# Row gathers ahead of two low parts, the short chunk's parts made at chunk 2, and zeros queued before a small table load

### Which function is being tuned?

```python
logits = h @ router_w.T
probs = jax.nn.softmax(logits.astype(jnp.float32), axis=-1)
top_vals, top_idx = jax.lax.top_k(probs, K)                      # K = 4 of E = 16
top_vals = top_vals / jnp.maximum(top_vals.sum(-1, keepdims=True), 1e-09)
...
g = jnp.einsum('nh,ehi->eni', h, w_gate)
u = jnp.einsum('nh,ehi->eni', h, w_up)
y = jnp.einsum('eni,eih->enh', jax.nn.silu(g) * u, w_down)
routed = jnp.einsum('enh,ne->nh', y, comb)
shared = jax.nn.silu(h @ sh_gate) * (h @ sh_up) @ sh_down
sg = jax.nn.sigmoid(h @ sh_gate_w)
return (routed + sg * shared).reshape(orig)
```

### What does the change do?

The gathers of the first seven tiles go ahead of the low parts of the first two experts on GpSimd. The short chunk gets high-part buffers of its own, and all its parts are made at chunk 2, ahead of chunk 4's. The 4 MB of zeros for `picks` are queued before the load of `seg_row` rather than after it. The second and third pieces of zeros for `y` wait for four and eight transposed tiles. The transpose of tile 1 goes ahead of the short chunk's second down product. In chunks 1 to 3 ScalarE makes the next chunk's gate and up high parts ahead of its own `inner_hi` of half 0.

```diff
+    PARTS = (*range(SF - 1), SF, SF - 1)
...
+        with ExitStack() as early:
+            sb("ahead_short", [P, RING - 4, KD, P], at=early)
+            short_hi = sb("short_hi", [P, KD, P], F32R, at=early)
+            dn_short = sb("dn_short", [P, D], F32R, at=early)
...
+        def parts_by(f):
+            return PARTS.index(f) + 1
...
-            sp.wait_ge(segs_out, 16)
-            sp.dma_start(seg_row[:], seg_table.rearrange("(o c) v -> o c v", o=1)).then_inc(segs_in, 16)
-
             sp.wait_ge(zeros_done, 1)
             sp.dma_start(picks.rearrange("(p q) d -> p q d", p=P),
                          zeros[:].unsqueeze(1).to_broadcast([P, TILES, D])).then_inc(picks_clear, 16)
+            sp.wait_ge(segs_out, 16)
+            sp.dma_start(seg_row[:], seg_table.rearrange("(o c) v -> o c v", o=1)).then_inc(segs_in, 16)
+
             sp.wait_ge(up_ready, NH * SHARED)
             for c, (a, b) in enumerate(CLEAR):
+                if c:
+                    sp.wait_ge(tr_ready, TPH * c)
                 sp.dma_start(y[:, a:b, :], zeros[:].unsqueeze(1).to_broadcast([P, b - a, D])).then_inc(y_zero[c], 16)
...
             def chunk_gate_up(f):
-                if f == SF:
-                    pool.wait_ge(hot_done, NT)
-                pool.wait_ge(wgu_hi_done, f + 1)
+                pool.wait_ge(wgu_hi_done, parts_by(f))
...
-            for f in range(SHARED):
+            for f in PARTS:
                 chunk_gate_up(f)
                 chunk_down(f)
-            for e in range(LOW_EARLY):
-                down_low(e)
...
                 while gathered < gathers_by[v]:
                     gather(gathered)
                     gathered += 1
+                if v == 0:
+                    for e in range(LOW_EARLY):
+                        down_low(e)
                 if v + LOW_EARLY < E:
                     down_low(v + LOW_EARLY)
...
                 gate_half(f, 0, rows)
+                if f > 0 and parts:
+                    act.wait_ge(up_ready, unit_of(f, 0))
+                    high_gate_up(parts[0])
                 high_half(f, 0, rows)
...
+                if f == 2:
+                    gu, dn = shared_parts(SF)
+                    high_gate_up(gu)
+                    high_down_part(dn)
                 high_half(f, 1, rows)
...
             for f in range(SHARED):
-                chunk(f, shared_parts(f + 1) if f + 1 < SHARED else None, P if f < SF else SR)
+                chunk(f, shared_parts(f + 1) if f + 1 < SF else None, P if f < SF else SR)
...
             down(SF, 0, slot_of(SF), last=True, rows=SR)
             transpose_rows(0)
+            transpose_rows(1)
             down(SF, 1, slot_of(SF), last=True, rows=SR)
-            transpose_rows(1)
             gate_up_seg(0)
```

More of the change, by code:

```diff
@@ L391, in shared_parts @@
                 return gu, [(shared_d_lo[:, f, :], dn_hi[:, s, :], shared_d[:, f, :])]
-            gu = [(short_lo[:, :, g * SR:(g + 1) * SR], gu_hi[:, s, 0, :, g * SR:(g + 1) * SR],
+            gu = [(short_lo[:, :, g * SR:(g + 1) * SR], short_hi[:, :, g * SR:(g + 1) * SR],
                    shared_gu[:, g, :, SF * P:IS]) for g in range(2)]
-            return gu, [(shared_d_lo[0:SR, SF, :], dn_hi[0:SR, s, :], shared_d[0:SR, SF, :])]
+            return gu, [(shared_d_lo[0:SR, SF, :], dn_short[0:SR, :], shared_d[0:SR, SF, :])]
         def shared_out(n):
@@ L536, in chunk_down @@
             def chunk_down(f):
-                pool.wait_ge(wdn_hi_done, f + 1)
+                pool.wait_ge(wdn_hi_done, parts_by(f))
                 for lo, hi, raw in shared_parts(f)[1]:
@@ L625, in _, with high_gate_up @@
             nc.scalar.activation(gates_hl[:, :, 0:LG], gates_w[:], ACT.Copy).then_inc(gates_hi_done, 1)
-            def high_parts(gu, dn):
+            def high_gate_up(gu):
                 for _, dst, raw in gu:
@@ L631, in high_parts, with high_down_part @@
                 last.then_inc(wgu_hi_done, 1)
+            def high_down_part(dn):
                 for _, dst, raw in dn:
@@ L643, in _ @@
                     act.wait_ge(shared_in, 16 * 4)
-                    high_parts(*shared_parts(0))
+                    gu, dn = shared_parts(0)
+                    high_gate_up(gu)
+                    high_down_part(dn)
                 for o in range(KD):
@@ L755, in chunk @@
                         act.wait_ge(down_done, unit_of(f, 0))
-                    for _, dst, raw in dn:
-                        last = nc.scalar.activation(dst, raw, ACT.Copy)
-                    last.then_inc(wdn_hi_done, 1)
+                    high_down_part(parts[1])
+                if f == 2:
+                    gu, dn = shared_parts(SF)
+                    high_gate_up(gu)
+                    high_down_part(dn)
                 high_half(f, 1, rows)
@@ L1363, in gate_up @@
                 if t == 0:
-                    pe.wait_ge(wgu_lo_done, f + 1)
+                    pe.wait_ge(wgu_lo_done, parts_by(f))
                 def operands(g):
-                    return [(gu_hi[:, s, g, k, :],
+                    return [(short_hi[:, k, :] if short else gu_hi[:, s, g, k, :],
                              short_lo[:, k, :] if short else shared_gu_lo[:, g, k, f * P:(f + 1) * P],
@@ L1385, in down @@
                 if t == 0:
-                    pe.wait_ge(wdn_lo_done, f + 1)
+                    pe.wait_ge(wdn_lo_done, parts_by(f))
+                high = dn_short if f == SF else dn_hi[:, s, :]
                 groups = [(shared_out(t * TPH + j), slice(j * P, (j + 1) * P)) for j in range(TPH)]
@@ L1389, in down @@
                 for j, (dst, cols) in enumerate(groups):
-                    nc.tensor.matmul(dst, inner_hi[0:rows, t, cols], dn_hi[0:rows, s, :], start=first and j % 2 == 0,
+                    nc.tensor.matmul(dst, inner_hi[0:rows, t, cols], high[0:rows, :], start=first and j % 2 == 0,
                                      stop=False, skip_group_check=True)
@@ L1395, in down @@
                 for dst, cols in groups:
-                    mm = nc.tensor.matmul(dst, inner_lo[0:rows, t, cols], dn_hi[0:rows, s, :], start=False, stop=last,
+                    mm = nc.tensor.matmul(dst, inner_lo[0:rows, t, cols], high[0:rows, :], start=False, stop=last,
                                           skip_group_check=True)
```

### What does the profiler show before the change?

The page is one execution under the profiler, slowest core; times in us unless marked ns, Lnnn a source line. Parts: engine busy times, 40 slices in busy tenths (PEclk is TensorE's granted clock), DMA queues, the critical chain, the costliest instruction groups (busy, mean ns, idle before and its releaser), DMA issues.

```text
span 200.0 us, 4029 instructions
## 1 busy us (share of the span) xinstructions
PE 189.3 (95%) x1115; PEld 153.2 (77%) x1115; DVE 138.7 (69%) x402; ACT 105.5 (53%) x270; POOL 91.7 (46%) x117
## 2 busy tenths in 40 slices
PE   6899999999999989699999999999999999998990
PEld 6677779978888877477877787778777777777990
DVE  0467233687889988598998776646669756667684
ACT  2437668535264455687878775656545344534000
POOL 6000320153131097898898925777747554440000
PEclk9999999999999999999999999999999999999997
DMA  5999999999706978952123931445433122126992
GB/s 147 248 367 322 344 336 273 240 170 216 240 13 228 351 264 258 352 187 80 57 81 76 216 109 57 154 149 146 161 129 107 57 75 84 54 79 202 380 362 111
DMA packets 30656, 37.42 MB, mean 187 GB/s; under 512 B 4697, under 2 KB 26026, under 8 KB 30378
## 3 DMA queue, kind: packets, MB, share of 16 engines
q1 hardware_dynamic: 26130, 27.83, 46.8%
q0 software_dynamic: 3024, 8.98, 15.2%
q10 hardware_dynamic: 1480, 0.34, 0.8%
HBM read 22.97 MB, written 9.98 MB: 165 GB/s over the span
## 4 chain that ended last, share of the span: by engine, by line
PE 55%; SPq 16%; DMA 13%; DVE 8%; issue 4%; POOL 1%; ACT 1%; DVEq 1%; POOLq 0%
PE gate_ps L1484 27%; PE acc L1524 13%; DMA down_short<-in_L_ffn_w_down_dram 10%; SPq L445 10%; PE up_ps L1460 3%; DMA rows<-h_rows,slot_token 3%; DVE lane_hot L981 3%; PE acc L1494 2%; PE acc L1495 2%; SPq L449 2%; PE up_ps L1554 1%; DVE up_ps L919 1%; DVE inner_lo L926 1%; SPq L440 1%; PE gate_ps L1554 1%
## 5 line engine op out<-in xcount | busy, mean ns | idle before, releaser
L1484 PE MATMUL gate_ps<-routed_gu,hg 128*128 x188 | 63.4, 459 | 0.0
L1484 PEld LDWEIGHTS gate_ps<-routed_gu,hg 128*128 128x128 f32 x188 | 32.2, 190 | 10.0
L574 POOL DMA_INDIRECT picks<-y,slot_dest x28 | 28.6, 1022 | 24.0 <-DVE y L1137 21.6
L563 POOL DMA_INDIRECT rows<-h_rows,slot_token x32 | 31.8, 993 | 7.7 <-issue 6.8
L789 ACT ACTIVATE r_silu<-gate_ps 128x176 f32<-128x176 f32 x47 | 14.9, 318 | 28.8 <-PE gate_ps L1484 28.7
L1095 DVE TENSOR_TENSOR r_inner<-gate_ps,r_silu 128x112 f32<-128x112 f32 x47 | 12.8, 273 | 21.2 <-ACT r_silu L789 21.0
L1137 DVE SCALAR_TENSOR_TENSOR y<-acc,weights,y 128x256 f32 x47 | 22.5, 479 | 7.1 <-issue 3.4
L533 POOL TENSOR_TENSOR shared_gu_lo<-shared_gu,gu_hi 128x256 fp32r<-128x256 f32 x10 | 7.8, 802 | 39.6 <-ACT gu_hi L747 24.4
L727 ACT ACTIVATE hg<-hs 128x256 f32 x47 | 19.3, 411 | 2.8 <-ACT hs L708 0.7
L1105 DVE TENSOR_TENSOR innerT_lo<-acc,innerT_hi 128x256 fp32r<-128x256 f32 x47 | 19.4, 414 | 0.0
L796 ACT ACTIVATE innerT_hi<-acc 128x256 fp32r<-128x256 f32 x47 | 18.1, 385 | 1.1 <-PE acc L1495 1.1
(11 more groups left out here) (213 smaller groups left out, 437.2 us busy)
## 6 DMA issues: line engine op xcount, KB each, us to landing
picks<-zeros SPq DMA_DIRECT2D x1, 4096.0 KB, 13.9
pick_sb<-picks SPq DMA_DIRECT2D x7, 512.0 KB, 7.1
routed_gu<-in_L_ffn_w_gate_dram SPq DMA_DIRECT2D x8, 352.0 KB, 5.2
routed_gu<-in_L_ffn_w_up_dram SPq DMA_DIRECT2D x8, 352.0 KB, 6.0
down_short<-in_L_ffn_w_down_dram SPq DMA_DIRECT2D x2, 1024.0 KB, 20.4
y<-zeros SPq DMA_DIRECT2D x2, 1024.0 KB, 8.3
down_w<-in_L_ffn_w_down_dram SPq DMA_DIRECT2D x1, 1792.0 KB, 16.7
y<-zeros SPq DMA_DIRECT2D x12, 128.0 KB
```

The lines of the kernel that those rows point to most:

```text
L563: nc.gpsimd.indirect_dma_start(rows[:, t % ROWS, :], None, h_rows, bass.IndirectOffsetOnAxis(ap=slot_token[:, t:t + 1], axis=0)).then_inc( ...
L574: nc.gpsimd.indirect_dma_start(picks, bass.IndirectOffsetOnAxis(ap=slot_dest[:, t:t + 1], axis=0), y[:, t % RING, :], None).then_inc(sent[ ...
L1484: mm = nc.tensor.matmul(rgu_ps[b][:, 0:2 * I], hg[:, b, k, :], routed_gu[:, bass.ds(expert[v], 1), k, :].rearrange("p o c -> p (o c)"), st ...
```

### How fast was the old version?

| what | before |
|---|---|
| median of three runs | 203.48 us (202.52 to 203.59) |
| the profiled execution's own time | 201.86 us |
| its span | 200.0 us |
| PE busy | 189.3 us (95%) |
| DVE busy | 138.7 us (69%) |
| ACT busy | 105.5 us (53%) |
| POOL busy | 91.7 us (46%) |
| mean granted TensorE clock | 0.994 of full |
| PE share of the chain that ended last | 55% |
| idle time of PE ahead of `up_ps` L1460 (tile transposes), released by the gather of `rows` | 1.5 us |

### Faster or slower?

The kernel now needs 1.4% less time.

| what | before | after |
|---|---|---|
| median of four runs each, same chip | 203.0 us (202.51 to 203.59) | 200.4 us (199.69 to 200.48) |
| ratio after to before | | 0.9863, 95% interval 0.9821 to 0.9905 |
| the profiled execution's own time | 201.86 us | 199.69 us |
| its span | 200.0 us | 197.8 us |
| PE busy | 189.3 us | 188.9 us |

The account below looks back on a forecast made before the run. TensorE was taken as the bound, running without a gap to the last segment after its two stops. A gain of 1.6 us at the second segment plus 0.1 to 0.3 gave 203.48 - 1.7 = 201.8 us, range 200.3 to 204.0.

Parts of the forecast that it names:

- the wait for the gathered rows: TensorE's 1.53 us stop for tile 2's rows goes; the second segment then needs its copy `hg`, ended at 81.06 us.
- the low parts of two experts behind the gathers: On GpSimd, 1.43 us of low parts move behind the gathers; first gather 1.4 to 2.1 us ahead of 73.12.
- `hg` as a fixed floor: Second segment's first matmul, at 82.64 us, can't start before its copy `hg` ends at 81.06; gain 1.6 us.
- the 0.68 us wait for the short chunk's low parts: TensorE's stop before the segments goes, but mostly does not pass through VectorE, full around 72 to 76 us.
- the sum of 1.7 us: Whole gain: 1.6 us at the second segment, plus 0.1 to 0.3 from the earlier start and moved transpose.
- The zeros for `y`: Gather 2 took 6.24 us beside 2.5 MB of zeros; with 0.5 MB left, expected by about 78.5, not 82.3.
- The way to a slower kernel: `seg_row` queues behind 4 MB of zeros, lands about 76 us; time about 206 us; slower by over 0.5%: 0.14.

### Why was the prediction right about the direction and a third too small?

Forecast was a gain of 1.7 us, from 203.48 to 201.8 (200.3 to 204.0); measured were 2.6 us, from 203.0 to 200.4, at the lower edge of that range. At the start of the segments the forecast missed by more, 1.7 us against 3.1; part of that lead was lost again at the end.

**The main cause.** TensorE lost three waits ahead of the segments: 0.40 us at chunk 2 for GpSimd's low parts of that chunk, 0.68 us for the short chunk's low parts, and 1.53 us for the gathered rows of tile 2, 2.61 us in all, with one of 0.31 us for the segment's `hg` left. From there on it runs nearly without a gap, so the lead lasts: 3.09 us at the second segment and 2.79 at the closing sum, counted from the shared expert's first matmul. The waits make 2.30 of the 3.09 us; the rest lies in shorter pauses around them, as at the product that reads `lane_hot`.

**Right: the wait for the gathered rows goes, and what stays is the segment's copy of its tile.** It was forecast that TensorE would next wait for `hg`, and it does, for 0.31 us.

**Wrong in its reason: the low parts of two experts behind the gathers.** The prediction had the gathers start 1.4 to 2.1 us sooner because 1.43 us of low parts and the short chunk's parts moved out of their way. They started 2.4 us sooner (73.12 to 70.74), but not through the low parts: with these put back ahead of the gathers the kernel took 200.39 us, since GpSimd then makes them at 59.5 us, while it has nothing else to do. What had held GpSimd was its wait for the last `lane_hot`, with the short chunk's parts and all else in a row behind it. Of the 2.4 us, 1.05 come from the indices themselves, which were ready at 69.84 instead of 70.89 us, and the rest from GpSimd being free. Making the short chunk's parts early, without that wait, and changing nothing else, brought 203.34 to 201.66 us.

**A term left out: the edit on ScalarE.** The prediction priced the gathers, the short chunk and the zeros, and never the small edit by which ScalarE makes the next chunk's high parts ahead of its own `inner_hi`. That edit alone took the kernel before from 203.34 to 201.36 us (ratio 0.9894, interval 0.9862 to 0.9927). It takes the 0.40 us wait at chunk 2 away: undone in the kernel after, exactly this wait came back. The median then rose from 200.4 to 201.27 us, but the two intervals overlap. The edit also brings GpSimd's subtractions forward, yet by itself not off VectorE's `lane_hot` work: with it alone two groups of four still took 1.77 and 1.23 us, where one took 2.29 before and each takes 0.73 undisturbed. They are clear of it in the kernel with all parts.

**The step that failed: `hg` as a fixed floor.** The sum took the start of the second segment's matmuls, 82.64 us, less the end of its `hg`, 81.06, and held that end in place: VectorE was full around 72 to 76 us, so the 0.68 us wait for the short chunk's low parts would mostly not pass through it. It did pass. `hg` ended at 79.45 us, 1.6 sooner, and these 1.6 us are what the sum of 1.7 us lacked. The floor hung on TensorE's own short chunk: ScalarE makes `hg` behind its work on the short chunk's last product, for which it waited in both kernels (ScalarE's timeline, before and then after):

```profile
79.40 0.84 ACT L781 ACTIVATE x_sb<-acc,sg 128x256 f32<-128x256 f32 x2 [1.02 <-PE acc L1396]
```
```profile
77.80 0.84 ACT L794 ACTIVATE x_sb<-acc,sg 128x256 f32<-128x256 f32 x2 [1.15 <-PE acc L1410]
```

From the short chunk's first matmul to the end of `hg` it is 10.15 us before and 10.21 after, so the floor moved by as much as the short chunk did, which starts 1.7 us sooner: 0.55 of this stood already at chunk 2, and 0.99 come between the start of the product that reads `lane_hot` and the short chunk, 0.68 of them the wait. A busy VectorE was taken for one that can't go faster, too: `reached` took 1.60 us beside GpSimd's subtractions and 0.73 without, and the last `lane_hot` ended 2.2 us sooner, 1.56 of them from the group that had met the subtractions. But the shorter `reached` is worth at most 0.1 us of the stretch up to `hg`: with the early short parts alone, where it took 0.72 us and no transpose was moved, that stretch was 10.07 us.

**The zeros for `y`, right in part.** It was said that gather 2 took 6.24 us to land because 2.5 MB of zeros were moved beside it. The spreading and the earlier start of the gathers seem to stand in for each other. With the zeros in one go but all else changed, the kernel took 200.19 us, no worse, and the rows were there 4.9 us after the gather's start at the latest. With ScalarE's order and the spread zeros alone, 4.6 us at the latest, it took 200.34 us, the whole gain; with ScalarE's order alone 201.36, on another chip and with intervals that overlap. The parts are not additive: ScalarE's order with the spread zeros gained 2.7 us and the early short parts alone 1.7, where all parts at once gained 2.6.

**The way to a slower kernel did not occur.** The 4 MB of zeros took 19.5 us instead of 13.9 in the queue ahead of the load of the segment table, yet the table's first reader had it at 69.2 us, 1.4 sooner than before. Whether these zeros help was not tried by itself, nor was the moved transpose; the kernel with two parts alone reaches 200.34 us without either.

What stays open: the kernel before's profiled execution was 1.1 us faster than its median, so that the waits of its usual execution may be longer than those read here, and a median difference of a few tenths between the variants is within their intervals.

### What carries over to other kernels?

Price every edit of a diff, the small reordering on a side engine too: an order of two operations on ScalarE, which fed GpSimd and through it TensorE earlier, gained by itself about as much (1.06%) as the early short parts did (0.85%). Before you take the end of an operation as a floor, ask what released it: if that is the bottleneck engine's own earlier work, the floor moves with every wait that goes there. And before you take a busy engine as full, compare the mean time of one operation with its fastest ones; where they differ, see what GpSimd does at that moment. When several parts of a change attack the same wait, run each alone and the sum without it: one part named first in a change may give nothing.

### What did the runs show of the hardware?

VectorE and GpSimd stood in each other's way. Four `lane_hot` operations in 2-byte numbers took 2.29 us while GpSimd subtracted and 0.73 while it didn't, in the kernels before and after and again in the runs that put GpSimd's work back on them (2.29 with ScalarE's order undone, 2.30 with the short chunk's parts alone); `reached`, with two inputs, took 1.60 against 0.73. The price depends on how the two fall on each other: with ScalarE's order alone, two groups of four took 1.77 and 1.23 us beside subtractions, and `reached` 0.95. The Trainium skill's page "SBUF — State Buffer", section "Who interferes with whom", says that the two engines share a pair of ports, that a VectorE operation in a two-port mode, or with two inputs from SBUF while GpSimd reads it, contends, and that the second to issue fully waits for the first. The longer times above agree with it; that the ports are their cause no run here shows.

TensorE's clock fell at the first segments in one profiled execution, that of the kernel with ScalarE's order alone. Busy time of the engines by stretch: length, then PE, PEld, DVE, ACT, POOL, and the granted clock, the third number from the end:

```profile
78.00:79.00 1.00, 0.74 (x7) 0.51 (x5) 1.00 (x4) 0.37 (x1) 0.69 (x2) 1.00 1.07 371
79.00:80.00 1.00, 1.00 (x4) 0.57 (x3) 1.00 (x3) 0.88 (x4) 0.69 (x2) 0.68 1.03 326
80.00:81.00 1.00, 1.00 (x4) 0.48 (x2) 0.03 (x1) 0.28 (x1) 0.88 (x1) 0.50 1.07 381
81.00:82.00 1.00, 1.00 (x4) 0.35 (x3) 0.00 (x0) 0.19 (x1) 0.82 (x1) 0.50 1.09 353
82.00:83.00 1.00, 1.00 (x4) 0.69 (x3) 0.84 (x3) 0.88 (x4) 0.87 (x2) 0.61 1.05 321
```

After a microsecond in which TensorE was busy for 0.74 us, it ran at 0.50 of full, 1.2 GHz, for two, and the first segment's four gate matmuls took 2.58 us where they took 1.45 in the kernel after. The kernel before, with a longer wait at the same place (1.53 us), kept a granted clock of 1.00 from 76 to 85 us. What decides it is not shown; the fall cost over a microsecond here, and how often it comes at this place was not measured.
